# A graph network on one core: the last row scalings shared by three engines, a normalization moved to ScalarE, a clip moved behind the transposition

**Trace summary.** The page is one execution under the profiler, slowest core; times in us unless marked ns, Lnnn a source line. Parts: engine busy times, 40 slices in busy tenths (PEclk is TensorE's granted clock), DMA queues, the critical chain, the costliest instruction groups (busy, mean ns, idle before and its releaser), DMA issues.

```text
span 3780.8 us, 47869 instructions
## 1 busy us (share of the span) xinstructions
PE 2482.1 (66%) x10427; PEld 1717.9 (45%) x10427; DVE 2272.4 (60%) x7861; ACT 984.5 (26%) x2684; POOL 2289.3 (61%) x2467
## 2 busy tenths in 40 slices
PE   3555555936777673677777624444478788888788
PEld 1333333714444442344444524444456556555567
DVE  3554444536666674566666713333366788888889
ACT  1545445400000002000000200000001566666653
POOL 3666665466666636666665266666634566666657
PEclk8667676957666777666667655555559899999999
DMA  5666565145555534555555123333322555655510
GB/s 157 176 168 170 167 174 165 58 136 158 157 159 157 158 92 121 144 155 162 156 158 146 42 62 90 90 90 90 90 65 90 155 167 168 175 169 167 166 51 30
DMA packets 291993, 496.07 MB, mean 131 GB/s; under 512 B 61465, under 2 KB 164398, under 8 KB 291721
## 3 DMA queue, kind: packets, MB, share of 16 engines
q0 software_dynamic: 106496, 288.31, 28.5%
q1 hardware_dynamic: 185225, 204.71, 18.1%
HBM read 434.20 MB, written 58.62 MB: 130 GB/s over the span
## 4 chain that ended last, share of the span: by engine, by line
PE 39%; issue 26%; DVE 13%; another core or an unknown queue 10%; POOL 5%; ACT 3%; DVEq 2%; DMA 1%; ACTq 0%; POOLq 0%; SPq 0%
PE PS L1642 19%; PE PS L1571 5%; POOL work L569 3%; PE PS L1701 3%; DVE ACC L1130 2%; PE PS L1729 2%; PE PS L1785 2%; PE PS L1673 2%; DVE work L1101 1%; ACT M L1919 1%; POOL rstd L493 1%; PE PS L1595 1%; DVE ACC L1233 1%; PE PS L1623 1%
## 5 line engine op out<-in xcount | busy, mean ns | idle before, releaser
L569 POOL DMA_INDIRECT work<-t_z,srcK x1248 | 1226.3, 983 | 643.0 <-issue 297.3
L1642 PE MATMUL PS<-work,M 128*128 128x260 f32 (+2 forms) x2496 | 1028.7, 545 | 405.2 <-issue 234.2
L1642 PEld LDWEIGHTS PS<-work,M 128*128 128x128 f32 x2496 | 587.2, 291 | 590.3 <-issue 459.7
L569 POOL DMA_INDIRECT work<-t_kv,srcK x416 | 427.3, 1027 | 271.0 <-PE PS L1701 171.9
L569 POOL DMA_INDIRECT work<-in_x,srcK x416 | 397.0, 954 | 251.3 <-issue 108.4
L1130 DVE TENSOR_TENSOR ACC<-ACC,PS 128x260 f32 (+2 forms) x1223 | 429.0, 351 | 197.5 <-PE PS L1642 125.2
L1571 PE MATMUL PS<-work,M 128*128 128x256 f32 x832 | 323.2, 532 | 255.6 <-issue 191.5
L1865 ACT ACTIVATE work<-PS,group_begins 128x4 f32<-128x4 f32 (+1 forms) x75 | 19.7, 263 | 1412.3 <-remote 552.7
L1571 PEld LDWEIGHTS PS<-work,M 128*128 128x128 f32 x832 | 193.6, 259 | 375.3 <-issue 344.5
L1101 DVE TENSOR_TENSOR work<-work 128x256 f32<-128x256 f32 x832 | 340.3, 409 | 22.1 <-issue 16.0
L947 DVE TENSOR_TENSOR ACC<-ACC,PS 128x256 f32 x416 | 173.3, 417 | 276.6 <-remote 177.2
(11 more groups left out here) (255 smaller groups left out, 3677.8 us busy)
## 6 DMA issues: line engine op xcount, KB each, us to landing
M<-t_hot SPq DMA_DIRECT2D x312, 256.0 KB
work<-t_dhot SPq DMA_DIRECT2D x312, 128.0 KB
t_hot<-M SPq DMA_DIRECT2D x104, 256.0 KB
work<-t_z,srcK POOLq DMA_INDIRECT x1248
work<-t_edge SPq DMA_DIRECT2D x208, 64.0 KB
t_dhot<-work SPq DMA_DIRECT2D x104, 128.0 KB
work<-in_x,srcK POOLq DMA_INDIRECT x416
work<-t_kv,srcK POOLq DMA_INDIRECT x416
```

What stands on the lines that cost most here:

```text
L569: pool.indirect_dma_start(out=slots[:, j, 0:width], out_offset=None, in_=table[:, :], in_offset=bass.IndirectOffsetOnAxis(ap=srcK[:, k:k + ...
L1642: mm(PS[k % 4][:, 0:cols], M[:, k % (4 * G), :], ring[:, k % RING[stage], 0:cols], start=True, stop=True)\
```

**Timings so far.**

| what | value |
|---|---|
| time, median of 3 runs | 3780.66 us (3772.9 to 3783.84) |
| profiled execution: its time, its span | 3782.89 us, 3780.8 us |
| busy: PE, DVE, ACT, POOL | 66%, 60%, 26%, 61% |
| mean granted TensorE clock | 0.72 |
| L1 dense stretch: first gat_sum (L1393), last projection (L1729) starts | 1406.6 us, 1453.5 us |
| L1, from one gat_sum to the next (1427.84 to 1429.59 us) | 1.75 us |
| L2a dense stretch: first self scaling (L523), last block copied out (L1959 starts) | 2117.1 us, 2161.2 us |
| L2a, pieces of L1419 on the chain from 2119.52 to 2136.2 us | 8 |
| L1, last additions of the pass with no scaling between (1402.62 to 1403.18 us) | 0.56 to 0.57 us apart |
| granted clock 1370 to 1400 us; 1410 to 1450 us; 2112 to 2155 us | 0.94; 0.92; 0.55 |

**Computes.**

```python
# _L1_gnn_ref: h is the output of the first layer
z = jnp.einsum('nd,hdf->nhf', h, W)
e = leaky_relu(es[src] + ed[dst], 0.01);  e = jnp.where(e == 0.0, -1000.0, e)
ex = jnp.exp(e - segment_max(e, dst)[dst]);  denom = segment_sum(ex, dst)
out = segment_sum((ex / denom[dst])[:, :, None] * z[src], dst)
x = _layernorm(x + out)                       # no gain, no bias

# _L2_gnn_ref, first GAT layer (edges and a self loop for each node)
h = jax.nn.relu(_gat_layer(x, src, dst, W1, att_src1, att_dst1, b1, N))
h = _gat_layer(h, src, dst, W2, att_src2, att_dst2, b2, N)
```

**Modification.** The last 32 of 416 row scalings of L1 and L2a are given out: of each four, two to VectorE, one to ScalarE, one to GpSimd. In the L1 dense stretch ScalarE normalizes in place (scale rstd, bias -mean*rstd, the bias made by a small VectorE operation), in place of VectorE's normalization and ScalarE's copy back; TensorE transposes `X` itself. In L2a the bias and the clip are applied by ScalarE while it copies the transposed block out of PSUM; VectorE's bias addition is gone, and TensorE transposes `ACC` itself. Batches of `scales` and the generator `slots` are introduced, with one batch per stage; PSUM banks of the two dense stretches are changed.

```diff
+HELPED = 2 * GS
+        def helper(stage, k):
+            if k < STEPS - HELPED or stage == "L2b":
+                return "vector"
+            return ("vector", "scalar", "vector", "pool")[k % 4]
...
+            def help_scale(stage):                      # GpSimd, behind the gather
+                width = WIDTH[stage]
+                for k in range(STEPS - HELPED, STEPS):
+                    if helper(stage, k) != "pool":
+                        continue
+                    j = k % RING[stage]
+                    pool.wait_ge(alphas_put.sem, alphas_put.at(stage, k // GS + 1))
+                    z = ring[:, j, 0:width].rearrange("p (h f) -> p h f", h=HEADS)
+                    nc.gpsimd.tensor_tensor(z, z, ring[:, j, width:width + HEADS].unsqueeze(2).to_broadcast([P, HEADS, HID]),
+                                            ALU.mult).then_inc(pool_scaled.sem, 1)
...
             gather(1)
-            pool.wait_ge(scales_made.sem, scales_made.at("L1", SCALES["L1"]))
+            help_scale("L1")
             flow(pool, VITERS, V, [(0, scale_sums), (1, power("gat"))])
...
-                        if early and 0 <= t - SOFAR < STEPS:
+                        if early and 0 <= t - SOFAR < STEPS and helper(stage, t - SOFAR) == "vector":
                             scale(t - SOFAR)
...
-            def input_free(b, v, r):
+            def gat_variance(b, v, r):
+
                 if due(b - V + 1):
-                    dve.wait_ge(in_turned.sem, in_turned.at("L1", b - V + 1))
-                    dve.wait_ge(kept.sem, kept.at("L1", b - V + 1))
-            flow(dve, VITERS, V, [(0, gat_sum), (0, statistics("gat", x_block)), (1, input_free),
-                                  (1, apply("gat", x_block, row_at(INPUT), input_ready)),
-                                  (0, mean_variance("gat")), (0, add_eps("gat"))])
-            gat_edges("L2a")
-            scales("L2a")
+                    dve.wait_ge(input_ready.sem, input_ready.at("L1", b - V + 1))
+                add_eps("gat")(b, v, r)
+
+            def gat_shift(b, v, r):
+
+                sig, i = norms_of["gat"], NORM_PLACE["gat"] + v
+                dve.wait_ge(sig["rstd"].sem, sig["rstd"].at("gat", b + 1))
+                vec.scalar_tensor_tensor(variance[:, i:i + 1], moments[:, i, 0:1], -1.0, rstd[:, i:i + 1], ALU.mult, ALU.mult)\
+                    .then_inc(sig["shift"].sem, 1)
+
+            gat_edges("L1", slots(VITERS, V, [(0, gat_sum), (2, gat_shift), (0, statistics("gat", x_block)),
+                                              (1, gat_variance), (0, mean_variance("gat"))]))
...
-            def self_bias(b, v, r):
-                dve.wait_ge(loop_added.sem, loop_added.at("L2a", b + 1))
-                vec.tensor_tensor(acc_block(b), acc_block(b), bias["b3"][:], ALU.add).then_inc(bias_added.sem, 1)
-            flow(dve, VITERS, V, [(0, self_scale), (1, self_bias), (0, self_add)])
-            gat_edges("L2b")
+            gat_edges("L2a", slots(VITERS, V, [(0, self_scale), (1, self_add)]))
+            gat_edges("L2b", None)
...
+                    for k in range(GS * g, GS * (g + 1)):       # ScalarE, behind the group's weights
+                        if helper(stage, k) != "scalar":
+                            continue
+                        j = k % RING[stage]
+                        act.wait_ge(alphas_put.sem, alphas_put.at(stage, g + 1))
+                        for h in range(heads):
+                            z = ring[:, j, h * HID:(h + 1) * HID]
+                            last = sc.activation(z, z, ACT.Copy, scale=ring[:, j, width + h:width + h + 1])
+                        last.then_inc(act_scaled.sem, 1)
...
+            def clipped_input(b, v, r):
+
+                act.wait_ge(in_turned.sem, in_turned.at("L2a", b + 1))
+                if due(b - V + 1):
+                    act.wait_ge(projected.sem, projected.at("L2a", b - V + 1))
+                for k in range(KC):
+                    last = sc.activation(inT[:, v, k, :], PS[TURN_BANK["L2a"]][:, k * P:(k + 1) * P], ACT.Relu, bias=b3c[:, k:k + 1])
+                last.then_inc(in_copied.sem, 1)
+
+            def gat_apply(b, v, r):
+
+                i = NORM_PLACE["gat"] + v
+                act.wait_ge(norms_of["gat"]["shift"].sem, norms_of["gat"]["shift"].at("gat", b + 1))
+                sc.activation(at_block(X, b), at_block(X, b), ACT.Identity, bias=variance[:, i:i + 1], scale=rstd[:, i:i + 1])\
+                    .then_inc(input_ready.sem, 1)
...
-            flow(act, VITERS, V, [(0, copied_input("L1", by(projected, "L1"))), (1, keep_input), (1, copy_out("L1", ZW, D))])
+            flow(act, VITERS, V, [(0, gat_apply), (1, copied_input("L1", by(projected, "L1"))), (2, copy_out("L1", ZW, D))])
             gat_edges("L2a")
             scales("L2a")
-            flow(act, VITERS, V, [(0, clip), (1, copied_input("L2a", by(projected, "L2a"))), (2, copy_out("L2a", HID + 2, HID))])
+            flow(act, VITERS, V, [(0, clipped_input), (1, copy_out("L2a", HID + 2, HID))])
```

More of the change, by code:

```diff
@@ L65, in each, with slots, flow @@
         body(it)
-def flow(eng, iters, width, hops, peeled=1):
+def slots(iters, width, hops):
     blocks = iters * width
     most = max(lag for lag, _ in hops)
[L73 to L78, removed]
+    for n in range(blocks + most):
+        for lag, work in hops:
+            b = n - lag
+            if 0 <= b < blocks:
+                work(b, b % width, b // width)
+        yield n
+def flow(eng, iters, width, hops, peeled=1):
+    for _ in slots(iters, width, hops):
+        pass
 def is_last(it, iters):
@@ L264, in build @@
         bias = {}
-        vectors = [("b2", L0_gnn_b2), ("b3", L2_gnn_b1), ("bf", L2_gnn_bf), ("bq", L3_gnn_bq),
+        vectors = [("b2", L0_gnn_b2), ("bf", L2_gnn_bf), ("bq", L3_gnn_bq),
                    ("bk", L3_gnn_bk), ("bv", L3_gnn_bv), ("bs", L3_gnn_bs), ("g1", L3_gnn_g1),
@@ L271, in build @@
         b1c = sb("b1c", [P, KC])
+        b3c = sb("b3c", [P, KC])
         bff1c = sb("bff1c", [P, FF // P])
@@ L282, in build @@
                         (b1c[:], L0_gnn_b1.rearrange("(k p) -> p k", p=P)),
+                        (b3c[:], L2_gnn_b1.rearrange("(k p) -> p k", p=P)),
                         (bff1c[:], L3_gnn_b_ff1.rearrange("(k p) -> p k", p=P))]
@@ L310, in build @@
         SCALES = {"L1": 2, "L2a": 12, "L2b": 12, "L3": 2}
+        BATCHES = {"L1": [(0, BLOCKS)], "L2a": [(0, BLOCKS)],
+                   "L2b": [(0, BLOCKS)], "L3": [(0, BLOCKS)]}
         AGE = [1, 3, 2, 2, 2]
@@ L363, in build @@
         onehot_made = signal("onehot_made", {"L0": STEPS, "L3": STEPS})
-        row_scaled = signal("row_scaled", each_of(["L0"] + GAT, STEPS))
+        row_scaled = signal("row_scaled", {"L0": STEPS, "L1": STEPS - HELPED // 2, "L2a": STEPS - HELPED // 2, "L2b": STEPS})
+        act_scaled = signal("act_scaled", each_of(["L1", "L2a"], HELPED // 4))
+        pool_scaled = signal("pool_scaled", each_of(["L1", "L2a"], HELPED // 4))
         step_summed = signal("step_summed", each_of(SUMMING, STEPS))
@@ L418, in build @@
         weights_made = signal("weights_made", {"L3": CHUNKS})
-        scales_made = signal("scales_made", SCALES)
-        scales_exp = signal("scales_exp", each_of(("L2a", "L2b"), 2))
+        scales_made = signal("scales_made", {s: n * len(BATCHES[s]) for s, n in SCALES.items()})
+        scales_exp = signal("scales_exp", {"L2a": 2, "L2b": 2})
         term_made = signal("term_made", each_of(LAYERS, BLOCKS))
@@ L423, in build @@
         loop_added = signal("loop_added", each_of(("L2a", "L2b"), BLOCKS))
-        bias_added = signal("bias_added", {"L2a": BLOCKS})
-        input_ready = signal("input_ready", each_of(LAYERS, BLOCKS))
+        input_ready = signal("input_ready", each_of(["L0", "L1", "L2b", "L3"], BLOCKS))
         in_turned = signal("in_turned", each_of(LAYERS, BLOCKS))
@@ L443, in build @@
                                   ("summed", "stats", "moments", "variance", "rstd")}
+                if name == "gat":
+                    norms_of[name]["shift"] = signal("gat_shift", {name: BLOCKS})
                 if name in ("attended", "fed"):
                     norms_of[name]["centred"] = signal(f"{name}_centred", {name: BLOCKS})
-        kept = signal("kept", each_of(("L0", "L1", "L2b", "L3"), BLOCKS))
+        kept = signal("kept", each_of(("L0", "L2b", "L3"), BLOCKS))
         TABLES = {"L0": 1, "L1": 1, "L2a": 1, "L2b": 2}
@@ L472, in landed, with scaled_rows, wait_scaled @@
             eng.wait_ge(mark.sem, landed_before[stage].get(mark, 0) + 16 * lot * (k // RING[stage] + 1))
+        def helper(stage, k):
+            if k < STEPS - HELPED or stage == "L2b":
+                return "vector"
+            return ("vector", "scalar", "vector", "pool")[k % 4]
+        def scaled_rows(stage, who, k):
+            return sum(helper(stage, i) == who for i in range(k + 1))
+        def wait_scaled(eng, stage, k):
+            who = helper(stage, k)
```

(95 more changed lines are left out.)

**After the run.** The kernel needs nearly the same time, 0.18% more.

The kernel became a little slower: 3787.36 us median (3778.25 to 3799.67, 42 runs) against 3780.79 us (3767.06 to 3794.14, 42 runs), ratio 1.0018 with a 95% interval of 1.0011 to 1.0025, which is 4 to 9 us.

The account below looks back on a forecast made before the run. VectorE set the L1 dense stretch at 1.75 us a block; the new order would make it 2.55. With 20 us lost, 8 and 4 gained, 3780.7 became 3789 us, within 3776 to 3802 in 8 cases of 10.

Parts of the forecast that it names:

- the ring forms: L1 dense stretch: gat_sum, statistics, eps, power, next scaling and next gat_sum follow each other, 0.80 us more a block.
- The other suspect: L1 dense stretch, follow-ups' rival: ScalarE's normalization or its longer path sets 2.30 us a block; no chance given.
- The size of the ring: L1 dense stretch: 2.55 us a block, 0.80 us more, 24 times, with the last block 20 us lost.
- the step from power to scaling: L1 dense stretch, on GpSimd: 0.63 us of the 2.55 us a block.
- The handover to gat_sum: L1 dense stretch, from GpSimd's scaling to VectorE's addition: about 0.1 us a block, behind 0.61 us of scaling.
- The removal of the bias addition in L2a: L2a dense stretch: 0.83 us leaves VectorE, eight times on the chain; 7 to 10 us come back.
- behind that TensorE sets the pace as before: L2a dense stretch, after GpSimd's own scaling is over: pace unchanged, so no more than 7 to 10 us come back.
- The shared scalings: Ends of both edge passes: sixteen of the last 32 scalings leave VectorE in each, 2 us a pass, 4 in all.
- The sum: Whole kernel: 20 us lost, 8 and 4 gained, 8 us more than 3780.7, thus 3789 us.
- The strongest way to a loss: L1 dense stretch at 2.9 us a block, TensorE at its lower clock, nothing returned in L2a: about 3804 us.
- The way to a gain: TensorE reaches its higher clock in L2a and the ends of the edge passes give 4 us each: 3777 us.
- the tails: Ends of the L1 and L2a edge passes: 2 us a pass expected, 4 us each in the case of 3777 us.

**Why the prediction was right.**

The forecast was 3789 us, "within 0.3%" as the likeliest outcome; 3787.4 us was measured, 0.18% slower.

The main cause of the outcome is a ring between two in-order engines in the L1 dense stretch, made by moving VectorE's addition of eps to the variance one slot later, behind the next block's gat_sum (VectorE's addition of the layer's result to `X`). It cost 13.3 us net in that stretch, and what the rest of the change gave back (3.9 us in the L2a dense stretch, 2.6 us from the shared scalings) was less. gat_sum of a block waits for GpSimd's scaling of the sums; that scaling stands behind the power of an earlier block in GpSimd's order; and the power waits for an eps addition that VectorE reaches only behind gat_sum. A block took 2.29 us in place of 1.75, and the stretch 65.8 us in place of 52.5. With eps back in its slot and all else of the change kept, a block took 1.50 us, the stretch 47.5 us, and the kernel was 0.31% faster than before (ratio 0.9969, interval 0.9951 to 0.9986). With the late eps and the order of VectorE's work that goes with it put into the kernel before, and ScalarE's work left as it was, a block took 2.38 us and the kernel was 0.54% slower than before (ratio 1.0054, interval 1.0037 to 1.0072).

Point by point:

- That the ring forms, and what is in it: right. The other suspect, ScalarE's new normalization (0.60 us), does not set the pace: the same operation stands in the form that takes 1.50 us a block.
- The size of the ring, forecast at 2.55 us a block and a loss of 20 us: too large; 2.29 us and 13.3 us were measured (the forecast's own terms add up to 2.57). It took the step from power to scaling, 0.63 us, from a stretch in which VectorE worked beside GpSimd; in the ring VectorE waits at that point, and the step took 0.52 us. It took the whole duration of the statistics, 0.43 us, where eps started 0.35 us behind their start. The handover to gat_sum, which it estimated at 0.1 us behind the scaling's 0.61, took 0.03 us.
- The removal of the bias addition in L2a, forecast at 7 to 10 us, 8 in the sum: too large; 3.9 us came back (48.4 to 44.5 us). The first half went as forecast: while GpSimd's scaling ran beside it, VectorE took 1.51 us for a block instead of 2.26. What failed is the step "behind that TensorE sets the pace as before". The clip moved into the copy out of PSUM as two activations (0.62 us together, where one copy had taken 0.39), the single PSUM bank then made transposition, clip and the next transposition follow each other, and a block took 1.47 us instead of the 1.23 of before. With two banks a block took 1.18 us and the stretch 40.8 us, 7.5 us less than before: the forecast gain was there, and half of it was lost to this second ring.
- The shared scalings, forecast at 4 us: right in kind, 2.6 us in the traces (1.1 in L1, 1.5 in L2a), and too small for the timed medians to show. In the last 16 steps the additions came 0.67 us apart with a scaling between them and 0.57 us without, as forecast, and half the scalings fewer gave 0.6 us a pass. The 16 steps before gave 0.5 and 0.9 us, less than the forecast's 2 us a pass needs.
- The sum: +13.3 - 3.9 - 2.6 = +6.8 us, against 6.6 us measured. The loss was forecast 6.7 us too large and the two gains together 5.5 us too large, and these errors nearly cancel. That the total of the forecast (+8) came within 2 us is in part luck; that a ring's loss would outweigh the two gains is not.

The strongest way to a loss, a ring of 2.9 us with TensorE at its lower clock in L1, did not come: the granted clock was 0.86 from 1410 to 1470 us. The way to a gain needed TensorE at its higher clock in L2a; it stayed at 0.50, which is the lower of its two levels, 1.2 GHz. With 20 us lost and 8 from the tails, the forecast's 3777 us also takes some 16 us from L2a, for which it gave no working.

**What to carry to other kernels.**

When an operation is moved one slot later on an in-order engine, write down for one block who waits for whom across the engines, with the orders of all of them: if the path comes back to where it started with only one block of advance, its whole length is the pace, whatever the engines' busy shares say. Idle times of two engines that name each other are the mark of it (here 0.97 and 1.16 us in every block). Putting the one lag back kept all of the change's gains here. After relieving one engine, check the buffer that the next two share: a single PSUM bank turns producer and consumer into a ring as soon as the consumer gets longer.

**What the runs showed of the hardware.**

- VectorE and GpSimd slow each other in the L2a stretch. VectorE's addition and scaling of 128x256 fp32 took 0.83 us while GpSimd scaled beside them and 0.41 us afterwards. The Trainium skill, page "SBUF — State Buffer", section "SBUF: two separate sides", says that the two engines share a pair of ports as an exclusive lock: of a VectorE operation with two SBUF inputs and a GpSimd operation that reads SBUF, the one that starts first holds the pair for its whole length and the other waits. These operations are of that kind, and the trace agrees that they hold each other up. It does not show the full length of the lock: side by side each engine finished an operation every 0.75 us, while VectorE alone started one every 0.34 us and GpSimd's scaling took 0.61 us alone (in the ring of L1), which is 0.95 us one behind the other.
- GpSimd's power of a 128x1 column took 0.66 us where it overlapped gat_sum, as in the kernel before, and 0.55 us where VectorE waited for it, as in the ring. That goes the way of the same section, but here too the delay of 0.11 us is shorter than the 0.25 us for which gat_sum still ran.
- VectorE's normalization of 128x256 fp32, which reads one tensor in SBUF, took 0.59 us beside GpSimd's scaling in the kernel before and 0.41 us in the kernel before with the late eps, where GpSimd was idle at that point.
- ScalarE's in-place normalization with a scale and a bias for each partition took 0.60 us for 128x256 fp32 in SBUF; the plain copy that it replaced took 0.41 us. No run here tries the scale and the bias one by one.
